# Retention attention with a routed MLP: who builds the diagonal queries, and the order of a round on three engines

## The diff under test

- The eight DMAs a round that filled `q_diag` are gone. ScalarE writes the whole of it with two activations a round, which copy `kq_t` with a scale per partition, 1 where the partition's head stands in that column block and 0 elsewhere (constant `own_head`). GpSimd's zeroing of `q_diag` is gone.
- TensorE's round now begins with `state_sums` and `kq_transposes`; `y_transposes` stands ahead of `inside`. The projections are two functions now, called one after the other.
- `across` makes 4 matmuls in place of 6: one of 256 columns holds the products of the query's high part with both parts of the state.
- VectorE's round begins with `state_sum` and `new_state`; `score_low` of groups 1 and 3 stand last, with `values_low` between them.
- ScalarE's and GpSimd's rounds have a new order as well.

```diff
--- before.py
+++ after.py
@@ -82,6 +82,7 @@
         "pair_no": (np.arange(NT)[None, :, None] * P + i[:, None, None]).repeat(2, 2).reshape(P, -1) * 2.0
         + np.tile([0.0, 1.0], NT),
         "spare_no": 2.0 * NT * P + i[:, None] * SJ + np.arange(SJ)[None, :],
+        "own_head": (local[:, None] % QH == np.arange(QH)[None, :]) * 1.0,
         "rank_low": np.tile(E - np.arange(E) * 1.0, (P, 1)),
     }
     at, where = 0, {}
@@ -311,16 +312,6 @@
                 sp.dma_start(pair_chunk[par][:, :, D:W], pair_info[:, bass.ds(n, 1)].rearrange("p a k w -> p (a k) w")).then_inc(s[f"rc{par}"], 16)
                 sp.dma_start(row_chunk[par][:], rows2[:, bass.ds(n, 1), :].rearrange("p a d -> p (a d)")).then_inc(s[f"rc{par}"], 16)
 
-            def queries_to_diagonal(n, par):
-
-                wait(sp, s["s_psum"], NB * (n - 1))
-                sp.wait_ge(s["kqt_h"], n + 1)
-                sp.wait_ge(s["kqt_l"], n + 1)
-                for h in range(HP):
-                    r = slice(h * DH, (h + 1) * DH)
-                    sp.dma_start(q_diag[r, par, :, :, h % QH * P:(h % QH + 1) * P].bitcast(F32).rearrange("p s c i -> p (s c) i"),
-                                 kq_t[r, par, 1].bitcast(F32).rearrange("p s (c i) -> p (s c) i", c=KC)).then_inc(s[f"q_diag{par}"], 16)
-
 
             sp.wait_ge(s["ln_xn"], 1)
             tokens_stage(0, 0)
@@ -329,8 +320,6 @@
             with sp.Fori(0, NS) as sl:
                 sp.dma_start(xs_slots[bass.ds(sl, 1)].rearrange("a p d -> (a p) d"),
                              spare_rows[:].rearrange("p j d -> p (j d)")).then_inc(s["spare_rows_out"], 16)
-            sp.wait_ge(s["r_zero"], 4)
-            queries_to_diagonal(0, 0)
             sp.wait_ge(s["rows_done"], 2)
             pairs_stage(0, 0)
             pairs_stage(1, 1)
@@ -343,8 +332,6 @@
 
                     wait(sp, s["xt_psum"], i + 2)
                     tokens_stage(i + 3, 1 - par)
-                if within(i + 1, NT):
-                    queries_to_diagonal(i + 1, 1 - par)
                 if within(i + 2, NT):
 
                     wait(sp, s[f"scat{par}"], (i - par) * 16 + 32)
@@ -434,8 +421,6 @@
         def _(pool):
             nc.gpsimd.memset(spare_rows[:], 0.0).then_inc(s["zeroed"], 1)
             nc.gpsimd.memset(state_r.bitcast(F32), 0.0).then_inc(s["r_zero"], 1)
-            for par in range(2):
-                nc.gpsimd.memset(q_diag[:, par].bitcast(F32), 0.0).then_inc(s["r_zero"], 1)
             nc.gpsimd.memset(v_wide.bitcast(F32), 0.0).then_inc(s["r_zero"], 1)
             pool.wait_ge(s["consts_in"], 16)
             pool.wait_ge(s["zeroed"], 1)
@@ -458,23 +443,27 @@
                         xs_rows, bass.IndirectOffsetOnAxis(ap=row_chunk[par][:, k:k + 1], axis=0),
                         pair_chunk[par][:, k, :], None).then_inc(s[f"scat{par}"], 16)
 
+            def score_low(i, par, g):
+
+                pool.wait_ge(s["s_h"], NB * i + g + 1)
+                wait(pool, s["y_psum"], i - 1)
+                nc.gpsimd.tensor_tensor(s_r[:, par, 1, g], s_f[:, g],
+                                        s_r[:, par, 0, g].bitcast(F32), ALU.subtract).then_inc(s["s_l_pool"], 1)
+
             def step(i, par):
-                if within(i, NT):
-                    for g in (0, 2):
-
-                        pool.wait_ge(s["s_h"], NB * i + g + 1)
-                        wait(pool, s["y_psum"], i - 1)
-                        nc.gpsimd.tensor_tensor(s_r[:, par, 1, g], s_f[:, g],
-                                                s_r[:, par, 0, g].bitcast(F32), ALU.subtract).then_inc(s["s_l_pool"], 1)
                 n, np_ = i + 1, 1 - par
                 if within(n, NT):
                     pool.wait_ge(s["k_h"], n + 1)
                     nc.gpsimd.tensor_tensor(k_r[:, np_, 1], kq_f[:, np_, 0:D], k_r[:, np_, 0].bitcast(F32), ALU.subtract).then_inc(s["k_l"], 1)
+                if within(i, NT):
+                    score_low(i, par, 0)
                 if within(i - 1, NT):
 
                     pool.wait_ge(s["st_h"], i)
                     nc.gpsimd.tensor_tensor(state_r[:, 1], state_f.rearrange("p c i -> p (c i)"),
                                             state_r[:, 0].bitcast(F32), ALU.subtract).then_inc(s["st_l"], 1)
+                if within(i, NT):
+                    score_low(i, par, 2)
                 if within(i + 2, NT):
                     chunk_scatter(i + 2, par)
 
@@ -573,46 +562,55 @@
 
                     wait(act, s["across_done"], n - 1)
                     nc.scalar.activation(kq_t[:, np_, :, 0], ps[:, 5, :].rearrange("p (w n) -> p w n", w=2), ACT.Copy).then_inc(s["kqt_h"], 1)
-                if within(i, NT):
-                    score_high(i, par, 0)
-                    score_high(i, par, 1)
+                if within(n, NT):
+                    act.wait_ge(s["k_f"], n + 1)
+
+                    wait(act, s["u_psum"], n - 1)
+                    nc.scalar.activation(k_r[:, np_, 0], kq_f[:, np_, 0:D], ACT.Copy).then_inc(s["k_h"], 1)
                 if within(i + 2, NT):
                     m = i + 2
                     act.wait_ge(s["xt_psum"], m + 1)
 
                     wait(act, s["q_psum"], m - 1)
                     nc.scalar.activation(xt[:, par, 0], ps[:, 4, 0:256], ACT.Copy).then_inc(s["xt_h"], 1)
+                if isinstance(i, int) and i == -2:
+                    act.wait_ge(s["r_zero"], 2)
+
+                    act.wait_ge(s["route"], 1)
+                    nc.scalar.activation(rt[2], rt[1], ACT.Exp).then_inc(s["route_exp"], 1)
+                if within(i, NT):
+                    score_high(i, par, 0)
+                if within(i - 1, NT):
+
+                    act.wait_ge(s["st_f"], i + 1)
+
+                    act.wait_ge(s["across_done"], i)
+                    nc.scalar.activation(state_r[:, 0], state_f.rearrange("p c i -> p (c i)"), ACT.Copy).then_inc(s["st_h"], 1)
+                if within(i, NT):
+                    score_high(i, par, 1)
                 if within(i, NT):
                     score_high(i, par, 2)
-                    score_high(i, par, 3)
-                if isinstance(i, int) and i == -2:
-                    act.wait_ge(s["r_zero"], 4)
-
-                    act.wait_ge(s["route"], 1)
-                    nc.scalar.activation(rt[2], rt[1], ACT.Exp).then_inc(s["route_exp"], 1)
-                if isinstance(i, int) and i == NT - 1:
-
-                    w_high(0, 0, 0)
-                if within(n, NT):
-                    act.wait_ge(s["k_f"], n + 1)
-
-                    wait(act, s["u_psum"], n - 1)
-                    nc.scalar.activation(k_r[:, np_, 0], kq_f[:, np_, 0:D], ACT.Copy).then_inc(s["k_h"], 1)
-                if within(i - 1, NT):
-
-                    act.wait_ge(s["st_f"], i + 1)
-
-                    act.wait_ge(s["across_done"], i)
-                    nc.scalar.activation(state_r[:, 0], state_f.rearrange("p c i -> p (c i)"), ACT.Copy).then_inc(s["st_h"], 1)
-                if within(n, NT):
-                    act.wait_ge(s["v_f"], n + 1)
-
-                    wait(act, s["y_psum"], n - 1)
-                    nc.scalar.activation(v_part(np_, 0), v_f[:, np_].rearrange("p (g h d) -> p g h d", g=NB, h=HB), ACT.Copy).then_inc(s["v_h"], 1)
                 if within(i - 2, NT):
                     m = i - 2
                     act.wait_ge(s["yt_psum"], m + 1)
                     nc.scalar.activation(y_t[:, bass.ds(m, 1)].rearrange("p a c i -> p (a c i)"), ps[:, 6, 0:256], ACT.Copy).then_inc(s["y_t"], 1)
+                if within(i, NT):
+                    score_high(i, par, 3)
+                if isinstance(i, int) and i == NT - 1:
+
+                    w_high(0, 0, 0)
+                if within(n, NT):
+                    act.wait_ge(s["kqt_l"], n + 1)
+
+                    wait(act, s["s_psum"], NB * (n - 1))
+                    for o in range(QH):
+                        nc.scalar.activation(q_diag[:, np_, :, :, o * P:(o + 1) * P], kq_t[:, np_, 1].rearrange("p s (c i) -> p s c i", c=KC),
+                                             ACT.Copy, scale=C["own_head"][:, o:o + 1]).then_inc(s["q_diag"], 1)
+                if within(n, NT):
+                    act.wait_ge(s["v_f"], n + 1)
+
+                    wait(act, s["y_psum"], n - 1)
+                    nc.scalar.activation(v_part(np_, 0), v_f[:, np_].rearrange("p (g h d) -> p g h d", g=NB, h=HB), ACT.Copy).then_inc(s["v_h"], 1)
                 if within(i + 2, NT):
                     m = i + 2
 
@@ -753,7 +751,7 @@
                     last = pe.transpose(ps[:, 4, k * P:(k + 1) * P], x_chunk[par][:, k * P:(k + 1) * P], ident)
                 last.then_inc(s["xt_psum"], 1)
 
-            def projections(n, par):
+            def key_value_projection(n, par):
 
                 pe.wait_ge(s["xt_h"], n + 1)
                 pe.wait_ge(s["xt_l"], n + 1)
@@ -763,6 +761,8 @@
                                          start=(m == 0 and k == 0), stop=(m == 2 and k == KC - 1))
```

(103 more changed lines are left out.)

## What the kernel has to compute

```python
xn = layernorm(x)                                   # x: (4, 1024, 256) float32
q, k, v = (xn @ W.T).reshape(b, t, 16, 16)          # for W_q, W_k, W_v
decay = where(i >= j, gamma[h] ** (i - j), 0)       # 16 heads, one gamma each
attn = einsum('bihd,bjhd->bhij', q, k) * decay / sqrt(16)
y = einsum('bhij,bjhd->bihd', attn, v)              # no softmax
attention = (groupnorm(y) * gn_weight + gn_bias) @ W_o.T
ffn = sum over the top 2 of 8 experts: gate * (relu(xn @ w1 + b1) @ w2 + b2)
return x + attention + ffn
```

## The kernel as it stood

| | before |
|---|---|
| median of 3 runs | 967.89 us (963.43 to 970.19) |
| profiled execution: time, span | 965.13 us, 963.1 us |
| PE busy, share of the span | 857.8 us, 89% |
| DVE busy | 763.6 us, 79% |
| ACT busy | 573.5 us, 60% |
| POOL busy | 561.7 us, 58% |
| DMA queue q1, share of 16 engines | 99408 packets, 151.49 MB, 51.4% |

### One profiled run, no edit

The page is one execution under the profiler, slowest core; times in us unless marked ns, Lnnn a source line. Parts: engine busy times, 40 slices in busy tenths (PEclk is TensorE's granted clock), DMA queues, the critical chain, the costliest instruction groups (busy, mean ns, idle before and its releaser), DMA issues.

```text
span 963.1 us, 22162 instructions
## 1 busy us (share of the span) xinstructions
PE 857.8 (89%) x7040; PEld 805.8 (84%) x7040; DVE 763.6 (79%) x1156; ACT 573.5 (60%) x1009; POOL 561.7 (58%) x409
## 2 busy tenths in 40 slices
PE   3949889889888888799899999999999999999865
PEld 1438778778777777699899999999999999999855
DVE  5687877777777778847888888888888888888476
ACT  3824444444443444338677787777777777777541
POOL 2217565666666666535566666666666666666254
PEclk9959999999999999959999999999999999999877
DMA  9923333333333333355577677777677777777487
GB/s 304 354 86 97 92 86 85 80 80 82 85 81 84 85 80 82 85 226 175 191 239 226 227 235 232 227 229 231 228 231 229 230 229 229 229 229 221 140 263 254
DMA packets 106249, 170.49 MB, mean 177 GB/s; under 512 B 30768, under 2 KB 77232, under 8 KB 96240
## 3 DMA queue, kind: packets, MB, share of 16 engines
q1 hardware_dynamic: 99408, 151.49, 51.4%
q0 software_dynamic: 6816, 18.69, 5.2%
HBM read 115.88 MB, written 33.18 MB: 155 GB/s over the span
## 4 chain that ended last, share of the span: by engine, by line
PE 60%; DVE 21%; issue 8%; ACT 3%; DMA 3%; another core or an unknown queue 2%; DVEq 1%; POOL 1%; SPq 0%; ACTq 0%
PE ps L706 23%; PE ps L904 22%; DVE arena_r L1142 5%; PE ps L794 5%; DVE arena_f L1149 4%; PE ps L779 2%; PE ps L889 2%; DMA arena_f<-pair_rows 2%; PE ps L819 1%; PE ps L724 1%; PE ps L762 1%; DVE arena_f L1173 1%; DVE y_stats L1165 1%; ACT arena_r L567 1%
## 5 line engine op out<-in xcount | busy, mean ns | idle before, releaser
L706 PE MATMUL ps<-arena_r 128*128 128x256 f32 (+1 forms) x2256 | 291.7, 285 | 20.1 <-DVE arena_f L1173 18.0
L706 PEld LDWEIGHTS ps<-arena_r 128*128 128x128 f32 x2256 | 277.6, 193 | 26.3 <-issue 24.2
L486 POOL TENSOR_TENSOR arena_r<-arena_f,arena_r 128x2048 fp32r<-128x2048 f32 x39 | 191.5, 4909 | 134.3 <-ACT arena_r L560 134.3
L904 PE MATMUL ps<-arena_r 128*128 128x256 f32 x1872 | 234.0, 285 | 0.8 <-DVE gn_t L1298 0.8
L904 PEld LDWEIGHTS ps<-arena_r 128*128 128x128 f32 x1872 | 230.3, 194 | 0.9 <-issue 0.9
L1235 DVE TENSOR_SCALAR arena_f<-arena_f 128x256 f32<-128x256 f32 x78 | 156.0, 2040 | 1.4
L560 ACT ACTIVATE arena_r<-arena_f 128x2048 fp32r<-128x2048 f32 x78 | 145.5, 1919 | 1.6 <-PE ps L706 1.6
L467 POOL TENSOR_TENSOR arena_r<-arena_f,arena_r 128x512 fp32r<-128x512 f32 x64 | 93.7, 1475 | 57.4 <-ACT arena_r L567 55.7
L819 PE MATMUL ps<-arena_r 128*128 128x128 f32 x1024 | 126.1, 284 | 0.0
L819 PEld LDWEIGHTS ps<-arena_r 128*128 128x128 f32 x1024 | 123.5, 201 | 0.0
L639 ACT ACTIVATE arena_f<-ps,arena_f 128x256 f32<-128x256 f32 x156 | 65.0, 471 | 94.3 <-PE ps L904 73.2
(11 more groups left out here) (141 smaller groups left out, 1060.2 us busy)
## 6 DMA issues: line engine op xcount, KB each, us to landing
arena_f<-w SPq DMA_DIRECT2D x78, 1024.0 KB, 6.0
xs_rows<-spare_rows SPq DMA_DIRECT2D x39, 258.0 KB, 3.3
arena_f<-xs_rows SPq DMA_DIRECT2D x39, 258.0 KB, 2.9
arena_r<-arena_r SPq DMA_DIRECT2D x256, 32.0 KB
pair_chunk<-xn SPq DMA_DIRECT2D x32, 256.0 KB, 2.6
arena_f<-pair_rows SPq DMA_DIRECT2D x16, 512.0 KB, 5.4
arena_f<-b SPq DMA_DIRECT2D x39, 128.0 KB, 4.5
xn<-x SPq DMA_DIRECT2D x8, 512.0 KB, 8.8
```

The lines of the kernel that those rows point to most:

```text
L486: nc.gpsimd.tensor_tensor(w1_r[par][:, 1], w1_raw[par], w1_r[par][:, 0].bitcast(F32), ALU.subtract).then_inc(s["w1_l"], 1)
L706: last = pe.matmul(out_ap, lhs(a), rhs(b), start=start and n == 0, stop=stop and n == 2, **kw)
L904: last = pe.matmul(ps[:, 2 + hp, o * SLOT:(o + 1) * SLOT], w1_r[par][:, a, at:at + P], xs_r[:, b, k * SLOT:(k + 1) * SLOT], start=(m == 0 ...
```

## Measured

New time over old: 0.920, so faster.

The changed kernel takes 889.1 us (885.5 to 892.2, 4 runs) where the kernel before takes 965.7 us: the ratio is 0.920, with an interval of 0.915 to 0.926.

A forecast was written before the change was run, and what follows sets the result against it. The prediction took TensorE and its handovers with VectorE to bound the attention rounds. A round of 10.7 us would lose 1.0 us, 32 rounds about 30 us, MLP slots unchanged: 967.9 - 30 = 938 us, 924 to 956 in 8 of 10 cases.

The forecast's parts named there:

- the new loop of 9.7 us: Inside, projections, VectorE's queries, two score lows of 0.96 us, values low, next inside, state sum behind: put at 9.7 us a round.
- TensorE alone, 9.0 to 9.3 us: Attention round after the change: TensorE's work by itself would come to 9.0 to 9.3 us.
- The round before, 10.7 us: Attention round of the kernel before: 180 state matmuls in 160 us, twelve a round, gave 15 rounds of 10.7 us.
- The waits for an unnamed source: 5.9 us of waits in the profile of the kernel before, taken as probably caused by the diagonal-query DMAs and going with them.
- The waits for state sum and output sum: TensorE's two idle spots, before output transposes and before across, 1.2 us a round; the change attacks both.
- the four across matmuls: Across loses two of six matmuls; 256 columns cost what 128 do, so 0.3 us a round leaves TensorE.
- ScalarE's copies: Two added copies of 0.62 us a round; ScalarE goes from 17.4 to about 22 us in 40 us, off the path.
- The danger named: Diagonal copies ahead of value highs, last score low behind values low: 1.25 us exposed each round, nothing else gained, 1008 us.

## Afterwards

### Why the forecast was wrong

The forecast was 938 us, with 924 to 956 us as its range; it is 889.1 us. The direction was right, the size was not: it took 1.0 us off a round of 10.7 us, and measured it is 2.4 us off one of 11.1 us.

**The main cause.** In the kernel before, VectorE lay on TensorE's path, and two costs that are told below made its part of it longer. TensorE could transpose and score only after VectorE's last products, and VectorE stood idle until both were back, 2.5 us a round (27.4 of 120 us, over 10.8 rounds). The score lows as VectorE's last work fill that time, and what TensorE waits for comes earlier. With this one move alone, on the kernel before, it took 913.5 us, 52.6 us less than the kernel before, where the whole change brings 76.6 us. The parts of the change overlap, so this is not its share: the whole change without this move took 915.1 us, 50.9 us less than before. In the changed kernel no wait for VectorE is left on TensorE, and TensorE sets the round.

**The step that failed: the new loop of 9.7 us.** The forecast held that a loop over two engines would bind: from inside (scores times values) over the projections, VectorE's queries, two score lows of 0.96 us and values low to the next inside. In the kernel after it is 8.0 us from the start of inside (253.14) to the end of the last score low (261.15), 0.8 us before TensorE comes to the next inside (261.94). The loop never bound; TensorE does, 100% busy, at 8.74 us a round. One term was mis-sized: the 0.96 us came from the kernel before, where a score low was slowed beside GpSimd's operations, and in the kernel after it takes 0.70 us, 0.5 us less for the two. That alone doesn't explain the miss, as with 0.96 us the loop would be 8.5 us, still below TensorE's. The forecast gives no terms for the rest. An estimate: the records of these operations in the timeline of the kernel before, state sum included, laid end to end come to 9.4 us (3.74 + 1.63 + 0.87 + 0.41 + 1.92 + 0.41 + 0.42), but each starts before the record ahead of it has ended; inside, for one, is recorded with 3.77 us in the kernel after, and the next group starts 3.60 us after its start.

**TensorE alone, 9.0 to 9.3 us.** It is 8.74 us. The forecast took TensorE's waits from its idle time, 1.2 us a round. By the starts of its groups (medians, 200 to 320 us) they were 1.9 us: 0.83 us behind inside, for the state sum; 0.79 us ahead of across (queries times state), for the output sum; and 0.3 us ahead of the transposes of queries and keys, for VectorE's queries, where the records show no idle time at all. There the six matmuls of across took 1.0 us to the next group, and the same six of the state sums 0.70 us. Each matmul's record lasts 0.28 us while the next starts 0.11 us on, so a wait looks 0.17 us shorter than it is. All three waits are gone, across takes 0.3 us less, and the scores take 0.91 us in place of 1.03 to the next group. From 11.1 us that leaves 8.8 us.

**The round before, 10.7 us.** It was 11.1 us. Fifteen rounds in 160 us came from counting matmuls in a stretch that cut rounds at both ends; the starts of one line, first to last, give it. Over 32 rounds this hid about 14 us. Outside the rounds the forecast expected no gain, and 5.9 us came there, 4.8 of them behind the last round's transposes; no run takes them apart.

**Two hidden costs.** Neither was in the sum. The scores' semaphore was raised 1.27 us late in the mean, beside GpSimd's indirect stores. With these stores left out of the kernel before a round took 10.0 us, 1.1 us less, with VectorE's operations as long as they were. The waits for an unnamed source were these late increments and not the DMAs of the diagonal queries, as the forecast thought probable. And VectorE's operations with two inputs in SBUF were stretched beside GpSimd's: 1.0 us a round. With GpSimd's score and key lows cut to one column, in the old order, both costs were gone: a round took 9.10 us and the kernel 906.2 us, 59.5 us less than before. So these two costs are what made much of VectorE's part of the path, and the new order sheds both: in the changed kernel the semaphore comes 0.04 us after the matmul, a score low takes 0.70 us and the state's product 0.52 us. How the 59.5 us split between the two is an estimate from sums, not shown.

**Two inputs in SBUF.** The Trainium skill, SBUF — State Buffer, section Who interferes with whom, says that a VectorE instruction with two SBUF inputs contends with a GpSimd instruction that reads SBUF, and that whichever comes second is blocked until the first is done, while one with a single SBUF input is not. The traces agree: a score low took 2.82 us beside two GpSimd operations and ended 0.58 us after the second of them, where it takes 0.69 us alone. The masked score, with one input in PSUM, took 0.68 us in the mean in every kernel.

**The waits for state sum and output sum, and the four across matmuls.** That both waits go and that across gets shorter held; the size of the waits is said above. From the first across matmul to the next group it is 0.41 us for the four; six of 128 columns take 0.70 us (the state sums of the kernel before, 311.12 to 311.82). That is the 0.3 us a round of the forecast.

**ScalarE's copies.** Off the path, as forecast. They take 0.71 us each, not 0.62, and ScalarE is busy 28 of 40 us, not 22, for the most part because 40 us now hold more rounds: it is 6.1 us a round in place of 4.8. The danger named, that they delay the value highs, did not come. Their worth was missed: with the diagonal queries by DMA again the changed kernel took 927.0 us, as the DMAs then release the scores in every round.

**What stays open.** TensorE's, ScalarE's and GpSimd's new orders were not tried each by itself, so how the 24 us beyond VectorE's order divide among them, the copies and the across matmuls is open. Known is that with the DMAs in place of the copies the round of the changed kernel is 9.75 us. Nor was VectorE's order tried with the semaphore still late, so its 52.6 us are not split into idle time filled and late semaphores avoided.

### What to carry to other kernels

Follow one loop over the engines once around before adding up savings: where engine A waits for B and B for A's last work, work of A that nobody needs soon belongs behind what B waits for. Don't take a duration from the old kernel into the new order when the operation shares time with another engine that may block it; look for the shortest that the same shape takes anywhere in the trace. Measure a round by the starts of one line and a wait by the starts of the groups around it, as idle time between overlapping records is too short. When a round gets shorter, look again at what had room in the longer one: here eight DMAs went from 2.3 to 3.8 us of slack to none.

### What the runs showed of the hardware

- Semaphore increments of TensorE came late around GpSimd's indirect stores: the first of the scores' in a round by 0.67 to 1.79 us. TensorE went on with its matmuls meanwhile, 0.11 us apart, and the increments of the next groups were held up with it: in the round whose scores end at 288.59, that of the token transposes came 1.45 us late and that of the state sums 0.91 us, both at 290.5 to 290.6, while that of inside came 0.01 us after its end. In the trace it looks like a long wait for a short matmul, or for an unnamed source. With the stores left out the first increment of the scores was never later than 0.02 us.
- A VectorE operation of 0.69 us took up to 2.82 us when two GpSimd operations ran beside it.
- A wait of TensorE of 0.3 us left no idle time in its records, as a matmul's record of 0.28 us reaches past the next one's start 0.11 us on.
- With a pause of 1.8 us in each round of 13.7 us the granted clock was 0.74 over the rounds, half the time at 2.4 GHz and half at 1.2 GHz. In the kernel before, whose records show two pauses a round, one of about 0.65 us and one of 0.3 to 1.2 us, once 1.7 us, it was 0.96 to 1.00 from 100 to 380 us.
